# Macaron block on one core: causal mask of the row maxima by TensorE for units of several heads, adapter keys with streamed weights, and a new order of steps

## The edit

1. Row maxima: for units of several heads TensorE adds the causal mask by a second matmul for each head (identity times a 128x128 bf16 mask, accumulated on the diagonal block of the scores), and VectorE takes the maxima of all heads of the bank with one `tensor_reduce`. Units of one head keep the fused mask and maximum of VectorE. GpSimd builds the new mask once.
2. Adapter keys: the adapter rows become the stationary operand and the key weights stream through, 512 columns at a time; the masked result is transposed in four pieces (step "akT"). `ak_rest` shares the space of `raw_aw`.
3. The transposes and cuts of the first two pieces of x for the attention move ahead of the last inner tile of the first feed-forward (`early`).
4. `PLACES`, `opening()` and `closing()` get a new order.

```diff
             "inner", NJ * T,
             [("inter", [P, NJ, T], F32R)],
-            [("probs", [P, 10 * T], F32), ("a_prob", [P, NT * 8, NA], F32), ("ident_b", [P, P], BF16),
+            [("probs", [P, 10 * T], F32), ("a_prob", [P, NT * 8, NA], F32), ("ident_b", [P, P], BF16), ("neg_mask", [P, P], BF16),
              ("rsum", [P, NT, GH], F32), ("a_sum", [P, NT * 8], F32)])
-        (self.staging,), (self.aw, self.raw_aw, self.ak_rest, self.av_mask, self.ak_mask, self.gate) = space(
+        (self.staging,), (self.aw, self.raw_aw, self.av_mask, self.ak_mask, self.gate) = space(
             "staging", 6 * C,
             [("raw", [P, 6 * C], F32)],
-            [("aw", [P, 2, NK, 8 * NA], F32R), ("raw_aw", [P, NK, 8 * NA], F32), ("ak_rest", [P, NK * 8 * NA], F32),
-             ("av_mask", [8 * NA, P], F32), ("ak_mask", [P, 8], F32), ("gating", [P, 1], F32)])
+            [("aw", [P, 2, NK, 8 * NA], F32R), ("raw_aw", [P, NK, 8 * NA], F32), 
+             ("av_mask", [8 * NA, P], F32), ("ak_mask", [8 * NA, P], F32), ("gating", [P, 1], F32)])
         (self.w_dn,), (self.w_proj, self.yT, self.v, self.o_cols, self.parts_late, self.top, self.top_neg,
                        self.top_rest) = space(
             "outer", 2 * NJ * C,
@@ -338,13 +338,15 @@
             pe.matmul(out, hi, xT[:, HI, k, :], start=(k == 0), stop=False)
             pe.matmul(out, hi, xT[:, LO, k, :], start=False, stop=False)
             mm = pe.matmul(out, lo, xT[:, HI, k, :], start=False, stop=(k == NK - 1))
+            if k < passed:
+                mm.then_inc(self.s_passed, 1)
         mm.then_inc(done, 1)
 
     def gate(self, pe, b, j):
         self.half_tile(pe, b, j, 0, GATE + j % 2, self.s_silu, self.s_gate, self.s_gate_lo)
 
-    def up(self, pe, b, j):
-        self.half_tile(pe, b, j, 1, self.up_bank(b, j), self.s_prod, self.s_up, self.s_up_lo)
+    def up(self, pe, b, j, passed=0):
+        self.half_tile(pe, b, j, 1, self.up_bank(b, j), self.s_prod, self.s_up, self.s_up_lo, passed)
 
     def down(self, pe, b, t, first, inner=range(NJ)):
         inter, w_dn = self.sh.inter, self.sh.w_dn
@@ -483,10 +485,13 @@
 
 
 
-    def inner_pe(self, pe, b):
+    def inner_pe(self, pe, b, early=0):
         for j in range(NJ):
+            if j == NJ - 1:
+                for k in range(early):
+                    self.transpose_x(pe, b + 1, k)
             self.gate(pe, b, j)
-            self.up(pe, b, j)
+            self.up(pe, b, j, early if j == NJ - 1 else 0)
 
     def outer_pe(self, pe, b, first, ahead):
         for t in range(NT):
@@ -500,13 +505,17 @@
             else:
                 self.down(pe, b, t, first)
 
-    def inner_act(self, act, b, between=None, last=True):
+    def inner_act(self, act, b, between=None, last=True, early=0):
         for j in range(NJ):
             if j:
                 self.sign_inner(act, b, j - 1)
             self.silu_inner(act, b, j)
             if between:
                 between(j)
+            if j == NJ - 1:
+                for k in range(early):
+                    act.wait_ge(self.s_passed, k + 1)
+                    self.cut_hi(act, b + 1, k)
             if j:
                 self.cast_inner(act, b, j - 1)
         if last:
@@ -521,9 +530,12 @@
                 self.scale(act, b, k - 1)
         self.scale(act, b, NT - 1)
 
-    def inner_dve(self, dve, b, start, ahead, last=True):
+    def inner_dve(self, dve, b, start, ahead, last=True, early=0):
         for j in range(NJ):
             self.multiply_inner(dve, b, j)
+            if j == NJ - 2:
+                for k in range(early):
+                    self.cut_lo(dve, b + 1, k)
             if last or j < NJ - 1:
@@ PLACES @@
-    ("load", 9, {(): (-9, 8)}),
-    ("stats", 8, {(0,): (-8, 6), (1,): (-8, 7), (2,): (-8, 8), (3,): (-8, 10)}),
-    ("rstd", 8, {(0,): (-7, 0), (1,): (-7, 1), (2,): (-7, 4), (3,): (-7, 4)}),
-    ("normal", 8, {(0,): (-7, 7), (1,): (-7, 8), (2,): (-7, 8), (3,): (-7, 10)}),
+    ("load", 9, {(): (-9, 4)}),
+    ("stats", 8, {(0,): (-8, 7), (1,): (-8, 7), (2,): (-8, 8), (3,): (-8, 10)}),
+    ("rstd", 8, {(0,): (-8, 10), (1,): (-7, 0), (2,): (-7, 1), (3,): (-7, 4)}),
+    ("normal", 8, {(0,): (-7, 5), (1,): (-7, 6), (2,): (-7, 7), (3,): (-7, 9)}),
     ("xt", 7, {(0,): (-6, 0), (1,): (-6, 3), (2,): (-6, 9), (3,): (-6, 10)}),
-    ("xlo", 8, {(0,): (-6, 1), (1,): (-6, 4), (2,): (-6, 9), (3,): (-6, 10)}),
+    ("xlo", 8, {(0,): (-6, 1), (1,): (-6, 4), (2,): (-6, 9), (3,): (-5, 0)}),
     ("hi", 8, {(0,): (-4, 9), (1,): (-2, 8), (2,): (0, 10), (3,): (2, 9)}),
-    ("rest", 8, {(0,): (-4, 9), (1,): (-2, 9), (2,): (0, 10), (3,): (2, 10)}),
+    ("rest", 8, {(0,): (-4, 10), (1,): (-2, 10), (2,): (1, 0), (3,): (2, 10)}),
...
-MAX_LATER = (0, 0, 0, 0, 0, 0, 0, -1)
+MAX_LATER = (0, 0, 0, 0, 0, 0, -1, -1)
@@ banks and set-up @@
-SHORT = ("xt", "ak", "av", "ascore", "amix", "aout", "mrow", "oT", "yt")
-SET_UP = ("constants", "lastsign", "lasttrunc", "lastcast", "cut_aw", "ones", "masks", "ak", "av")
+SHORT = ("xt", "ak", "akT", "av", "ascore", "amix", "aout", "mrow", "oT", "yt")
+SET_UP = ("constants", "lastsign", "lasttrunc", "lastcast", "cut_aw", "ones", "masks", "ak", "akT", "av")
-        return SPARE + step[2]
+        return SPARE + 1 - step[2]
@@ opening @@
-        ("constants",), ("fx", 0), ("fx", 1), ("lastsign",), ("qk", 0, 0, 0), ("fx", 2), ("fx", 3), ("cut_aw",), ("qk", 0, 0, 1),
-        ("lasttrunc",), ("qk", 0, 0, 2), ("qk", 0, 0, 3), ("qk", 0, 1, 0), ("turn", 0, 0, 0), ("sum", 0, 0), ("turn", 0, 0, 1),
-        ("stack", 0), ("turn", 0, 0, 2), ("turn", 0, 1, 0), ("qk", 0, 1, 1), ("lastcast",), ("qk", 0, 1, 2), ("qk", 0, 1, 3),
...
+        ("constants",), ("lastsign",), ("lasttrunc",), ("lastcast",), ("qk", 0, 0, 0), ("fx", 2), ("fx", 3),
+        ("cut_aw",), ("qk", 0, 0, 1), ("qk", 0, 0, 2), ("turn", 0, 0, 0), ("qk", 0, 0, 3), ("turn", 0, 0, 1), ("qk", 0, 1, 0),
+        ("sum", 0, 0), ("turn", 0, 0, 2), ("qk", 0, 1, 1), ("qk", 0, 1, 2), ("qk", 0, 1, 3), ("turn", 0, 1, 0), ("turn", 0, 1, 1),
+        ("turn", 0, 1, 2), ("fdown", 0), ("hi", 0), ("rest", 0), ("mid", 0), ("low", 0), ("stack", 0), ("fout", 0), ("fstore", 0),
...
@@ -1007,13 +1020,19 @@
             if kind == "ak":
                 out = take_short(step)
                 pe.wait_ge(s_aw_lo, 1)
+                for k in range(NK):
+                    mm = three(out[0:8 * NA, :], lambda part: aw[:, part, k, :],
+                               lambda part: w[:, part, k, C:2 * C], k == 0, k == NK - 1)
+                mm.then_inc(s_ak_mm, 1)
+            if kind == "akT":
+                out = take_short(step)
+                pe.wait_ge(*short_read(b, "ak"))
                 for c in range(NK):
-                    for k in range(NK):
-                        mm = three(out[:, c * NA:(c + 1) * NA], lambda part: w[:, part, k, C + c * P:C + (c + 1) * P],
-                                   lambda part: aw[:, part, k, 0:NA], k == 0, k == NK - 1)
+                    mm = pe.transpose(out[:, c * 8 * NA:(c + 1) * 8 * NA], a_T[:, c * P:(c + 1) * P], ident[0:8 * NA, 0:8 * NA])
                 mm.then_inc(s_ak_mm, 1)
             if kind == "av":
                 out = take_short(step)
+                pe.wait_ge(s_aw_lo, 1)
                 for k in range(NK):
                     mm = three(out[0:8 * NA, :], lambda part: aw[:, part, k, :],
                                lambda part: w[:, part, k, 2 * C:3 * C], k == 0, k == NK - 1)
@@ -1022,6 +1041,8 @@
                 c, which, k = a
                 if k == 0:
                     take_long(b, "qk", c, which)
+                    if b == 0 and c == 0:
+                        pe.wait_ge(f1.s_prod, NB * NJ - 1 + which)
                 if b and c == 0 and which == 0:
@@ -1074,6 +1095,9 @@
                 t, h0, nh = UNITS[u]
                 n, slot = b * G + g, g % SLOTS
                 bank = SMAX + (n * NU + u) % 2
+                if n == 0 and u == 0:
+                    pe.wait_ge(s_masks, 2)
+                    pe.wait_ge(s_cast, 1)
                 wait(pe, s_max, n * NU + u - 1)
                 if u == 0:
                     pe.wait_ge(*stack_landed(b, g))
@@ -1081,13 +1105,14 @@
                 for h in range(h0, h0 + nh):
                     out = ps[:, bank, (h - h0) * m:(h - h0 + 1) * m]
                     mm = pe.matmul(out, q_stack[0:KROWS, slot, h, t * P:(t + 1) * P], k_stack[0:KROWS, slot, h, 0:m],
-                                   start=True, stop=True)
+                                   start=True, stop=nh == 1)
+                    if nh > 1:
+                        mm = pe.matmul(out[:, t * P:m], ident_b[:, :], neg_mask[:, :], start=False, stop=True)
                 mm.then_inc(s_smm, 1)
             if kind == "mrow":
                 g, = a
                 out = take_short(step)
                 pe.wait_ge(s_top, (b * G + g + 1) * 5)
-                pe.wait_ge(s_cast, 1)
@@ -1331,8 +1356,12 @@
             b, kind, *a = step
```

(106 more changed lines are left out.)

79 lines of the change are left out of this document (21 added, 58 removed), and 40 rows, old and new, of the table PLACES.

## The computation

```python
out = trunc(clip(down * 128, -128, 127))            # the feed-forward: ternary weights, int8 steps
x = x + 0.5 * ffn(layernorm(x))

q, k, v = split(x_n @ w_attn.T)                     # x_n = layernorm(x); rope on q and k
scores = where(causal, q @ k.T / 4, -inf)
y = softmax(scores) @ v
ak, av = adapter_wte @ w_k.T, adapter_wte @ w_v.T   # 10 rows
y = y + gating * softmax(q @ ak.T / sqrt(512)) @ av
x = x + y @ w_proj.T

x = x + 0.5 * ffn(layernorm(x))
```

## The kernel as it stood

| | before |
|---|---|
| median of 3 runs | 1232.75 us (1229.92 to 1236.91) |
| profiled execution, own time | 1229.71 us |
| its span in the profile | 1228.0 us |
| PE busy | 1176.1 us, 96% |
| DVE busy | 810.6 us, 66% |
| ACT busy | 598.0 us, 49% |
| POOL busy | 356.2 us, 29% |
| chain that ended last | PE 88%, DVE 5%, ACT 3%, issue 2% |
| DVE row maxima (L1509) | 512 heads, 241.8 us, idle before them 65.5 us |

### Its profile

One profiled execution on the slowest core, in us unless ns is written; L12 is line 12 of the kernel. 1 busy time (PEld: TensorE's weight loads), 2 busy tenths in 40 slices (PEclk: granted clock), 3 DMA queues, 4 the chain that ended last, 5 costly groups with the idle time before them and its releaser, 6 DMA issues.

```text
span 1228.0 us, 20047 instructions
## 1 busy us (share of the span) xinstructions
PE 1176.1 (96%) x6780; PEld 857.3 (70%) x6780; DVE 810.6 (66%) x2088; ACT 598.0 (49%) x1031; POOL 356.2 (29%) x490
## 2 busy tenths in 40 slices
PE   6999999999898999999999999998899999999997
PEld 5878888888776555556655665554578788888886
DVE  5765655656756887788778877886545555565544
ACT  4533333323522676766676667675754333333332
POOL 5710000002331356644554455356335000000000
PEclk9999999999996999999999999999999999999999
DMA  6502011031021212222212221235033210200101
GB/s 210 164 26 86 1 44 60 0 141 56 16 95 39 90 61 75 72 80 81 83 64 84 81 85 58 89 115 167 28 104 105 69 60 1 102 0 17 52 1 52
DMA packets 55198, 86.42 MB, mean 70 GB/s; under 512 B 6660, under 2 KB 27780, under 8 KB 55108
## 3 DMA queue, kind: packets, MB, share of 16 engines
q1 hardware_dynamic: 54819, 84.76, 20.4%
q10 hardware_dynamic: 288, 0.52, 0.1%
HBM read 47.12 MB, written 12.58 MB: 49 GB/s over the span
## 4 chain that ended last, share of the span: by engine, by line
PE 88%; DVE 5%; ACT 3%; issue 2%; POOL 1%; DMA 1%; ACTq 0%; DVEq 0%; POOLq 0%
PE all_ps L365 13%; PE all_ps L338 12%; PE all_ps L340 12%; PE all_ps L339 12%; PE all_ps L1123 6%; PE all_ps L1108 6%; PE all_ps L1083 5%; PE all_ps L952 5%; PE all_ps L953 5%; PE all_ps L954 5%; PE all_ps L1131 1%; PE all_ps L1069 1%; PE all_ps L1051 1%; PE all_ps L314 1%; DVE small_prod L454 1%
## 5 line engine op out<-in xcount | busy, mean ns | idle before, releaser
L1509 DVE CUSTOM_DVE_ANT_0 all_ps<-all_ps,outer_parts_late 128x384 f32<-128x384 f32 (+3 forms) x512 | 241.8, 512 | 65.5 <-PE all_ps L1083 63.9
L338 PE MATMUL all_ps<-all_xT,weights_gate_up 128*128 128x512 f32 (+1 forms) x704 | 275.2, 391 | 1.0 <-DVE all_xT L434 1.0
L340 PE MATMUL all_ps<-all_xT,weights_gate_up 128*128 128x512 f32 (+1 forms) x704 | 274.4, 390 | 0.0
L339 PE MATMUL all_ps<-all_xT,weights_gate_up 128*128 128x512 f32 (+1 forms) x704 | 274.3, 390 | 0.0
L1297 ACT ACTIVATE inner_probs<-all_ps 128x512 f32<-128x512 f32 (+1 forms) x352 | 189.1, 558 | 116.4 <-PE all_ps L1108 112.3
L365 PE MATMUL all_ps<-outer_down,inner_inter 128*128 128x512 f32 (+1 forms) x704 | 167.4, 394 | 0.3 <-ACT small_sign L410 0.3
L454 DVE SCALAR_TENSOR_TENSOR small_prod<-small_sign,small_prod 128x512 f32<-128x512 bf16 (+1 forms) x120 | 91.9, 766 | 102.2 <-ACT small_sign L397 63.2
L338 PEld LDWEIGHTS all_ps<-all_xT,weights_gate_up 128*128 128x128 f32 (+1 forms) x704 | 130.5, 185 | 31.2 <-issue 2.3
L340 PEld LDWEIGHTS all_ps<-all_xT,weights_gate_up 128*128 128x128 f32 (+1 forms) x704 | 130.5, 185 | 29.5
L339 PEld LDWEIGHTS all_ps<-all_xT,weights_gate_up 128*128 128x128 f32 (+1 forms) x704 | 130.5, 185 | 29.4
L365 PEld LDWEIGHTS all_ps<-outer_down,inner_inter 128*128 128x128 f32 (+1 forms) x704 | 130.5, 188 | 27.2 <-ACT small_sign L410 0.5
(11 more groups left out here) (134 smaller groups left out, 1752.3 us busy)
## 6 DMA issues: line engine op xcount, KB each, us to landing
weights_stacks<-weights_parts SPq DMA_DIRECT2D x384, 64.0 KB
staging_raw<-in_w_gate_up SPq DMA_DIRECT2D x17, 512.0 KB, 3.6
h<-all_res SPq DMA_DIRECT2D x32, 256.0 KB, 2.1
all_xa<-h SPq DMA_DIRECT2D x8, 1024.0 KB, 5.7
all_res<-h SPq DMA_DIRECT2D x32, 256.0 KB, 2.7
staging_raw<-in_w_downT SPq DMA_DIRECT2D x20, 256.0 KB, 2.8
all_res<-in_x SPq DMA_DIRECT2D x16, 256.0 KB, 3.6
out_y<-all_res SPq DMA_DIRECT2D x16, 256.0 KB, 2.1
```

The costliest lines, as they stand in the source:

```text
L338: pe.matmul(out, hi, xT[:, HI, k, :], start=(k == 0), stop=False)
L339: pe.matmul(out, hi, xT[:, LO, k, :], start=False, stop=False)
L340: mm = pe.matmul(out, lo, xT[:, HI, k, :], start=False, stop=(k == NK - 1))
L1509: ins = dve.tensor_tensor_reduce(scores, scores, late[:, T - m:T], 1.0, -3e38, ALU.add, ALU.max, top[:, g % 2, t, h:h + 1])
```

## Timing with the edit

The kernel now needs 0.65% more time.

| | before | after |
|---|---|---|
| median | 1232.15 us (1229.92 to 1236.91, 4 runs) | 1241.19 us (1239.62 to 1242.17, 4 runs) |
| ratio to before | 1 | 1.0065, 95% interval 1.0042 to 1.0088 |
| profiled execution, its span | 1229.71, 1228.0 us | 1241.34, 1239.6 us |
| PE busy, matmuls | 1176.1 us, 6780 | 1187.5 us, 7004 |
| DVE busy, instructions | 810.6 us, 2088 | 785.7 us, 1670 |

The kernel became slower by about 9 us by these medians, 8 us by the ratio. The two profiles differ by 11.6 us, in part because the profiled execution of before reached the last inner tile of the first feed-forward 2.0 us earlier (317.31 against 319.27 us). The change moves no work of TensorE ahead of that point: three kernels with edits behind it only reach it at 317.24, 319.10 and 319.74 us.

The account below looks back on a forecast made before the run. TensorE was taken to set the pace in mid-attention (busy 98.8 of 100 us), so VectorE's relief there gains nothing. The terms +14 - 5.5 - 3.5 - 4 - 3 = -2 us gave 1230 us, 8 times in 10 between 1219 and 1241 us.

Parts of the forecast that it names:

- 14 us more for mask matmuls of TensorE: Attention, units with several heads: 256 added mask matmuls at 55 ns each cost 14 us, nearly all on the path.
- 16 us less in the passage from the first feed-forward into the attention: Opening of the attention: four savings of 5.5, 3.5, 4 and 3 us set against the mask matmuls.
- the 3.5 us for the clock: Opening up to about 386 us: without short matmuls at the lower clock, what follows runs faster; 3.5 us off.
- the 4 us for the moved transposes: Before the last inner tile: moving two of x's four transposes removes most of a 3.2 us VectorE wait; 4 us.
- The adapter keys by streaming weights give back 5.5 us: Opening, 367.35 to 376.11: 48 short matmuls (8.8 us) become twelve of 512 columns (2.8 us) plus transposes (0.5 us).
- The shorter first maxima and the new order give 3 us: First row maxima, where TensorE waits: one reduction for each bank, with the new order, saves 3 us.
- What was said against the direction: Opening and closing: reordering opens new waits, clock drops again, only the adapter's 5.5 us return; about 1241 us; slower 0.22.

## Looking back

### Why the forecast of no change was wrong

The forecast was a sum: 14 us more for mask matmuls of TensorE, against 16 us less in the passage from the first feed-forward into the attention, -2 us in all, 1230 us. The kernel took 1241.19 us, 9 us more than before. **The main cause is the 256 mask matmuls: TensorE is busy 98.8 of 100 us in the middle of the attention, and without these matmuls alone the changed kernel took 1230.24 us, 10.95 us less.** The same price shows in two more pairs of runs: 11.35 us in the order of the old kernel (1241.73 against 1230.38 us) and 10.74 us in the changed kernel with one repair (1237.52 against 1226.78 us). The kernels without the mask matmuls leave the causal mask out of the maxima of units with several heads; they serve to price it.

The forecast counted this loss, somewhat too high. What failed is the gain of 16 us that was to outweigh it: of its four terms, the 3.5 us for the clock hardly came, and the 4 us for the moved transposes came out as a loss of 2 us in their stretch.

Step by step:

1. *The mask matmuls cost 14 us, nearly all on the path.* The mechanism was right, the size too large: 10.7 to 11.4 us at the end. The step of 55 ns that was read from the transposes of the row maxima is what they take: in the old order the batch grew by 3.62 us for 64 of them, 57 ns each. In the new order it grew by 3.10 us, 48 ns each. What takes up the rest was not tried. Before the change TensorE was busy only 88.4 of the 100 us from 800 to 900 us, so some of the mask matmuls of the last batch may cost nothing there.
2. *The adapter keys by streaming weights give back 5.5 us.* Right in kind. The stretch from the adapter's values to the first maxima fell from 14.64 to 9.95 us, 4.7 us; left out was that TensorE now waits 0.94 us for VectorE to mask the product ahead of its transposes. With this part alone the kernel took 1229.66 us, a ratio of 0.9975 (0.9956 to 0.9994), about 3.1 us. Part of the 4.7 us is the luck of one execution: in two other kernels with the old keys the same stretch took 13.67 and 11.59 us, and of that second difference 2.4 us are the same 48 short matmuls, during which the clock fell later (6.38 against 8.76 us).
3. *Without the slow short matmuls the clock stays up, 3.5 us.* This step failed. In part it was counted twice: the 8.8 us from which the second step was taken already hold the short matmuls at the lower clock, 33 of the 48 at 0.21 us from start to start. What could still come was the time behind them, and little of it came. The granted clock from 340 to 380 us rose from 0.86 to 0.97, but from 380 to 420 us it was 0.90 against 0.88. TensorE reaches the first maxima and, as before, finds VectorE still at its instructions on the adapter's keys (375.68 to 377.9 us); it waits 2.16 us where it had stood idle for 1.77 us, and the matmuls of 512 columns behind it last 0.63 instead of 0.39 us, as they did before. From the start of the first maxima to the end of these slow matmuls it was 9.3 us after the change and 10.0 us before.
4. *Two transposes of x moved ahead of the last inner tile remove 4 us of waiting.* This step failed with the wrong sign, and it is the largest miss, 6 us. The diff put the last truncation and the last cast of the feed-forward ahead of the cuts of the other two pieces of x in the same list. ScalarE works its list in order, so the cut waited for the cast, the cast for VectorE, and TensorE for the cut: 4.64 us instead of 3.17, with slow matmuls behind it as before. From the last inner tile to the adapter's values the time grew from 44.16 to 46.26 us. With truncation and cast together moved behind the cuts the wait was 2.01 us, this stretch was 42.1 us (319.09 to 361.18; 43.6 us when the mask matmuls were left out too), and the kernel took 1237.52 us, 3.7 us less (without mask matmuls 1226.78 against 1230.24 us, 3.5 us). The list was in the diff; the forecast looked at which work moved, and not at what then stood ahead of the rest of it on the other engine. Even repaired, the move gave 0.5 to 2 us in this stretch and not 4.
5. *The shorter first maxima and the new order give 3 us.* Not settled: the reduction alone, without mask matmuls, gave 1230.38 us, a ratio of 0.9980 with an interval from 0.9958 to 1.0002. In the middle of the attention it gave 0.2 us a batch.

What was said against the direction was a sum of reordering that opens new waits, with about 1241 us. The time came out there, and one such wait was part of it; but that the number agrees is luck, as the order is not what mainly made it: with the old order and the mask by TensorE alone the kernel was as slow (1241.73 us).

The forecast thus counted four savings in one short passage as if they could be added, one of them partly twice, and took the place of the last cast for nothing. The sum by the runs is +11.0 (mask matmuls) + 3.7 (place of the last cast) - 3.1 (keys) = +11.6 us; the remaining -2.6 us to the +9.0 measured are the rest of the change, the moved transposes, the single reductions and the new order, which no run took apart. The kernel without both costs agrees: it is 6.0 us below before, of which the keys are 3.1. Of the new order one part shows, with single reductions and without mask matmuls on both sides: from the first maxima to the output of the second batch it takes 172.15 us against 169.67 us in the old order, and then 124.62 us a batch against 123.76 us. What no run measured is the part of the change worth keeping: the new keys and the moved cuts with the old masks of VectorE.

### What to carry to other kernels

Where one engine is busy 99% of a long stretch, moving work onto it costs most of its time from start to start, times the count (here 10.7 to 11.4 of 14 us), and relief of an engine that nobody waits for returns almost nothing. Savings in a passage between two phases should be counted one at a time along the order of each engine's list: a step moved earlier helps only if nothing that waits for another engine stands ahead of the steps that follow it. A stretch that was measured at the lower clock already holds what the clock costs, so that cost is not to be taken off a second time. And a difference of some us between two traces is compared with a third: the same 48 matmuls took 6.38, 8.46 and 8.76 us in three executions.

### What the hardware showed unexpectedly

The reduction over a whole bank relieves VectorE little. In the timeline of VectorE after the change:

```profile
377.86 1.28 DVE L1537 TENSOR_REDUCE outer_top<-all_ps 128x4 f32<-128x512 f32 x2
379.46 0.69 DVE L1537 TENSOR_REDUCE outer_top<-all_ps 128x2 f32<-128x512 f32 x1 [0.32 <-PE all_ps L1110]
```

A reduction of 512 elements takes about 0.65 us. In the kernel before, the fused mask and maximum started every 0.25 us for 128 elements (378.94, 379.19, 379.44, 379.69 us), so four heads took 1.0 us. Over the kernel VectorE's busy time fell by 25 us, from 810.6 to 785.7 us, 3%. The page "VectorE: DVE Perf Modes" of the Trainium skill (section "The perf-mode tier table (the rule you actually need)") lists `tensor_reduce` at the single rate for all operands; the trace fits that, in that 512 elements from PSUM cost the reduction no less than the fused form, whose 512-element instructions start 0.62 and 0.65 us apart (387.69, 388.31 and 388.96 us after the change).

The same wait can leave the clock up or take it down. Near the end of the attention TensorE waits 2.18 us for GpSimd in the traces of all eight kernels. TensorE's timeline of before:

```profile
899.12 0.41 PE L1123 MATMUL all_ps<-inner_probs,outer_v 128*17 128x128 f32 x8 [2.18 <-POOL inner_probs L1393]
899.46 0.50 PE L338 MATMUL all_ps<-all_xT,weights_gate_up 128*128 128x512 f32 x1
899.79 0.40 PE L339 MATMUL all_ps<-all_xT,weights_gate_up 128*128 128x512 f32 x1
```

And that of the kernel before with the adapter keys by streamed weights alone:

```profile
897.63 0.63 PE L1130 MATMUL all_ps<-inner_probs,outer_v 128*17 128x128 f32 x8 [2.18 <-POOL inner_probs L1400]
898.18 0.80 PE L338 MATMUL all_ps<-all_xT,weights_gate_up 128*128 128x512 f32 x1
898.78 0.63 PE L339 MATMUL all_ps<-all_xT,weights_gate_up 128*128 128x512 f32 x1
```

After it the matmuls of 512 columns last 0.40 us in the one and 0.63 us in the other. The granted clock is 1.00 from 899 to 902 us in the one and 0.50 from 898 to 900 us in the other. In two of the eight traces these matmuls stay at about 0.40 us up to the next output transpose; in the other six they come to 0.63 us, in three at once and in three about 1 us later. Counted from the last inner tile of the first feed-forward, the kernel with the new keys is 3.9 us ahead of before at the output transpose ahead of this wait (886.92 us there, 888.40 us before) and 2.5 us at the one behind it (902.26 and 902.32 us). So 1.4 of the 4.9 us that it had won by the fourth batch go at this one wait, in this pair of executions. How often the clock falls there over many executions was not measured, so whether that is why about 3.1 us arrive in the medians stays open.
